# Two heads of a linear-attention scan taken together instead of one after the other

## The diff under test

`ph_attn` now projects Q and K of both heads of a group before any scan, into separate buffers, with a transpose for each K (the second on a semaphore of its own, `tp2`). `_scan` is replaced by `_scan_pair`, which goes over the blocks once and does each step for both heads before the next step. The score and output tiles in PSUM, which alternated between blocks, are now one per head; the state's increment has a PSUM tile per head. The second Q buffer and the second transposed K lie in memory that this stage leaves unused. The scores of a block now wait for their own head's masks of the block before, no longer for the state update.

```diff
-    zalloc("pad", 128)
+    zalloc("kv_bf2", 128)
+    zalloc("qkdt0b", 256)
+    zalloc("qkdt1b", 256)
+    zalloc("kbuf2", T)
...
+    c.qbuf2 = biasb[:, :]
+    c.ktbuf2 = c.sqz
...
-def _ktranspose(c, h):
+def _ktranspose(c, h, kb, ktb, tsem):
...
-    tp = em.op("sync", s["tp"],
-               lambda e: e.dma_start(ktv, c.Z("kbuf"), transpose=True), 16)
-    em.wait("vector", s["tp"], tp)
+    tp = em.op("sync", tsem,
+               lambda e, ktv=ktv, kb=kb: e.dma_start(ktv, kb, transpose=True), 16)
+    em.wait("vector", tsem, tp)
...
         _vproj(c, c.arena2, g, st)
-        for hg in range(2):
-            h = 2 * g + hg
-            _fproj(c, c.arena2, c.dram["wq"], h * 128, c.Z("qbuf"), c.Z("wq"), st, "wq_war", s["wq"])
-            _fproj(c, c.arena2, c.dram["wk"], h * 128, c.Z("kbuf"), c.Z("wk"), st, "wk_war", s["wk"])
-            kr = _ktranspose(c, h)
...
-            _scan(c, h, hg, kr)
+        _fproj(c, c.arena2, c.dram["wq"], h0 * 128, c.Z("qbuf"), c.Z("wq"), st,
+               "wq_war", s["wq"])
+        _fproj(c, c.arena2, c.dram["wk"], h0 * 128, c.Z("kbuf"), c.Z("wk"), st,
+               "wk_war", s["wk"])
+        kr0 = _ktranspose(c, h0, c.Z("kbuf"), c.Z("ktbuf"), s["tp"])
+        _fproj(c, c.arena2, c.dram["wq"], h1 * 128, c.qbuf2, c.Z("wq"), st,
+               "wq_war", s["wq"])
+        _fproj(c, c.arena2, c.dram["wk"], h1 * 128, c.Z("kbuf2"), c.Z("wk"), st,
+               "wk_war", s["wk"])
+        kr1 = _ktranspose(c, h1, c.Z("kbuf2"), c.ktbuf2, s["tp2"])
...
+        _scan_pair(c, h0, h1, kr0, kr1)
...
+def _scan_pair(c, h0, h1, kr0, kr1):
...
+            pS=c.pS[hh], pO=c.pO[hh],
+            pKV=c.pAUX[:, 0:128] if hh == 0 else c.pAUX2[:, 0:128],
...
     for j in range(NBLK):
...
+        for hh in range(2):
+            S = hh_state[hh]
+            if S["mask"] is not None:
+                em.wait("tensor", s["vc"], S["mask"])
+            for u in range(2):
+                fn = (lambda e, j=j, u=u, S=S: e.matmul(
+                    S["pS"][:, u * 256:(u + 1) * 256],
+                    S["kb"][:, j * 256 + u * 128:j * 256 + (u + 1) * 128],
+                    S["qb"][:, j * 256:(j + 1) * 256], start=True, stop=True))
...
+        for hh in range(2):
+            S = hh_state[hh]
+            em.wait("vector", s["tn"], S["sc_mm"])
+            if S["intra_mm"] is not None:
+                em.wait("vector", s["tn"], S["intra_mm"])
...
+            S["mask"] = em.op("vector", s["vc"],
+                              lambda e, S=S: e.tensor_tensor(
+                                  S["q1t"][:, 128:256], S["pS"][:, 384:512],
+                                  S["dt"][:, 0:128], ALU.mult))
...
+            em.wait("scalar", s["vc"], S["stt"] if S["stt"] is not None else S["ktr"])
+            if S["inter_mm"] is not None:
+                em.wait("scalar", s["tn"], S["inter_mm"])
+            S["kc"] = em.op("scalar", s["sc"],
+                            lambda e, S=S: e.copy(S["kvbf"], S["kvs"]))
+        for hh in range(2):
+            S = hh_state[hh]
+            em.wait("tensor", s["sc"], S["kc"])
+            em.wait("tensor", s["vc"], S["qt"])
...
+            em.qop("tensor",
+                   lambda e, j=j, S=S: e.matmul(
+                       S["pO"][:, 0:256], S["kvbf"],
+                       S["qb"][:, j * 256:(j + 1) * 256], start=True, stop=False))
...
+            S["inter_mm"] = S["intra_mm"] = c.s["tn"].n
+            em.wait("tensor", s["vc"], S["stt"] if S["stt"] is not None else S["ktr"])
...
+        for hh in range(2):
+            S = hh_state[hh]
+            em.wait("scalar", s["tn"], S["intra_mm"])
+            S["evac"] = em.op("scalar", s["sc"],
...
+            em.wait("vector", s["tn"], S["kv_mm"])
+            S["stt"] = em.opw("vector", s["vc"],
+                              lambda e, S=S: e.scalar_tensor_tensor(
+                                  S["kvs"], S["kvs"], c.CO("bd")[:, S["h"]:S["h"] + 1],
+                                  S["pKV"], ALU.mult, ALU.add))
```

More of the change, by code:

```diff
@@ L132, in build_nc @@
              "x0", "x1", "t0", "t1", "wq", "wk", "wv", "wg0", "wg1",
-             "wo", "wf", "cst", "xp4"]
+             "wo", "wf", "cst", "xp4", "tp2"]
     c.s = {nm: Sem(big, nc, "s_" + nm) for nm in names}
@@ L359, in ph_consts @@
     g(lambda e: e.memset(c.Z("qkdt1"), 0.0))
+    g(lambda e: e.memset(c.Z("qkdt1b"), 0.0))
     if _lite >= 3:
@@ L545, in _fproj @@
     st[wkey] = c.s["tn"].n
-def _ktranspose(c, h):
+def _ktranspose(c, h, kb, ktb, tsem):
     em, s = c.em, c.s
-    ktv = c.Z("ktbuf").rearrange("p (cc t) -> p cc t", cc=NCH)
+    ktv = ktb.rearrange("p (cc t) -> p cc t", cc=NCH)
     em.wait("sync", s["sc"])
@@ L560, in _ktranspose @@
         last = em.op("vector", s["vc"],
-                     lambda e, t=tile, u=u, h=h: e.tensor_scalar(
-                         c.Z("ktbuf")[:, t * 128:(t + 1) * 128],
-                         c.Z("ktbuf")[:, t * 128:(t + 1) * 128],
+                     lambda e, t=tile, u=u, h=h, ktb=ktb: e.tensor_scalar(
+                         ktb[:, t * 128:(t + 1) * 128],
+                         ktb[:, t * 128:(t + 1) * 128],
                          c.CO("kdec")[:, 2 * h + u:2 * h + u + 1], None, ALU.mult))
@@ L599, in ph_prefix @@
             _fproj(c, c.arena1, c.dram["wk"], h * 128, c.Z("kbuf"), c.Z("wk"), st, "wk_war", s["wk"])
-            kr = _ktranspose(c, h)
+            kr = _ktranspose(c, h, c.Z("kbuf"), c.Z("ktbuf"), s["tp"])
             _kv_chain(c, h, hg, kr)
@@ L607, in ph_attn @@
     for g in range(int(os.environ.get("ATTN_GROUPS", str(H // 2)))):
+        h0, h1 = 2 * g, 2 * g + 1
         _vproj(c, c.arena2, g, st)
-        for hg in range(2):
-            h = 2 * g + hg
-            _fproj(c, c.arena2, c.dram["wq"], h * 128, c.Z("qbuf"), c.Z("wq"), st, "wq_war", s["wq"])
-            _fproj(c, c.arena2, c.dram["wk"], h * 128, c.Z("kbuf"), c.Z("wk"), st, "wk_war", s["wk"])
[L613 to L618, removed]
-            _scan(c, h, hg, kr)
@@ L622, in _scan @@
-def _scan(c, h, hg, ktiles_ready):
-    em, s = c.em, c.s
[L624 to L630, removed]
+        _fproj(c, c.arena2, c.dram["wq"], h0 * 128, c.Z("qbuf"), c.Z("wq"), st,
+               "wq_war", s["wq"])
+        _fproj(c, c.arena2, c.dram["wk"], h0 * 128, c.Z("kbuf"), c.Z("wk"), st,
+               "wk_war", s["wk"])
@@ new lines, in ph_attn @@
+        kr0 = _ktranspose(c, h0, c.Z("kbuf"), c.Z("ktbuf"), s["tp"])
[4 more added lines that the diff above has]
+        kr1 = _ktranspose(c, h1, c.Z("kbuf2"), c.ktbuf2, s["tp2"])
+        if "tap_q0" in c.taps and g == 0:
+            em.barrier(c.sems)
+            tap_store(c, c.tap_dram["tap_q0"], c.Z("qbuf"))
+            tap_store(c, c.tap_dram["tap_k0"], c.Z("kbuf"))
+            tap_store(c, c.tap_dram["tap_v0"], c.vbuf)
@@ new lines, in ph_attn @@
+        _scan_pair(c, h0, h1, kr0, kr1)
+def _scan_pair(c, h0, h1, kr0, kr1):
+    em, s = c.em, c.s
+    hh_state = []
+    for hh, h in enumerate((h0, h1)):
+        hh_state.append(dict(
+            h=h,
+            qb=c.Z("qbuf") if hh == 0 else c.qbuf2,
+            kb=c.Z("kbuf") if hh == 0 else c.Z("kbuf2"),
+            ktb=c.Z("ktbuf") if hh == 0 else c.ktbuf2,
+            q0t=c.Z("qkdt0") if hh == 0 else c.Z("qkdt0b"),
+            q1t=c.Z("qkdt1") if hh == 0 else c.Z("qkdt1b"),
+            kvbf=c.Z("kv_bf") if hh == 0 else c.Z("kv_bf2"),
+            kvs=c.kvst[:, h * 128:(h + 1) * 128],
+            qdec=c.Z("qdec")[:, h * 256:(h + 1) * 256],
+            dt=c.Z("dt")[:, h * 256:(h + 1) * 256],
+            pS=c.pS[hh], pO=c.pO[hh],
+            pKV=c.pAUX[:, 0:128] if hh == 0 else c.pAUX2[:, 0:128],
+            stt=None, mask=None, evac=None, inter_mm=None, intra_mm=None,
+            ktr=kr0 if hh == 0 else kr1,
+        ))
@@ L633, in _scan @@
     for j in range(NBLK):
[L634 to L706, removed]
+        for hh in range(2):
[7 more added lines that the diff above has]
+                    S["qb"][:, j * 256:(j + 1) * 256], start=True, stop=True))
+                if u == 0:
+                    em.qop("tensor", fn)
+                else:
+                    em.op("tensor", s["tn"], fn)
+            S["sc_mm"] = c.s["tn"].n
@@ new lines, in _scan_pair @@
+        for hh in range(2):
[3 more added lines that the diff above has]
+                em.wait("vector", s["tn"], S["intra_mm"])
+            em.op("vector", s["vc"],
+                  lambda e, S=S: e.tensor_tensor(S["q0t"], S["pS"][:, 0:256],
+                                                 S["dt"], ALU.mult))
+            S["mask"] = em.op("vector", s["vc"],
+                              lambda e, S=S: e.tensor_tensor(
+                                  S["q1t"][:, 128:256], S["pS"][:, 384:512],
+                                  S["dt"][:, 0:128], ALU.mult))
+            S["qt"] = em.op("vector", s["vc"],
+                            lambda e, j=j, S=S: e.tensor_tensor(
```

(51 more changed lines are left out.)

## What the kernel has to compute

```python
B, N, H = (2, 4096, 2048); NH, HD = (16, 128); BLK = 256
qkv = silu(einsum('bnf,of->bno', x, w_qkv))      # q, k, v per head
...
def step(kv, blk):                               # one block of 256 tokens, per head
    qi, ki, vi = blk
    o_inter = einsum('bhmd,bhde->bhme', qi * q_decay, kv)
    qk = einsum('bhmd,bhnd->bhmn', qi, ki) * diag_decay
    o_intra = einsum('bhmn,bhne->bhme', qk, vi)
    kv_new = block_decay * kv + einsum('bhmd,bhme->bhde', ki * k_decay, vi)
    return (kv_new, o_inter + o_intra)
_, out = lax.scan(step, kv0, (qb, kb, vb))
```

## Baseline

| what | value |
|---|---|
| time, median of 2 runs | 3962.12 us (3935.57 to 3988.68) |
| time of the profiled execution | 3929.89 us |
| its span | 3928.3 us (cores 3868.4 to 3928.3) |
| mean granted TensorE clock of the cores | 0.777 to 0.780 |
| busy: TensorE matmul | 2183.5 us, 56% |
| busy: VectorE | 957.7 us, 24% |
| busy: ScalarE | 574.7 us, 15% |
| chain that ended last | TensorE 55%, VectorE 20%, DMA 14%, issue 5%, ScalarE 4% |

### One profiled run, no edit

The page is one execution under the profiler, slowest core; times in us unless marked ns, Lnnn a source line. Parts: engine busy times, 40 slices in busy tenths (PEclk is TensorE's granted clock), DMA queues, the critical chain, the costliest instruction groups (busy, mean ns, idle before and its releaser), DMA issues.

```text
span 3928.3 us, 31847 instructions; the slowest of 8 cores (3868.4 to 3928.3 us)
## 1 busy us (share of the span) xinstructions
PE 2183.5 (56%) x11648; PEld 1152.6 (29%) x11648; DVE 957.7 (24%) x2292; ACT 574.7 (15%) x1113; POOL 144.9 (4%) x192
## 2 busy tenths in 40 slices
PE   0066656666207767677576675178865661273075
PEld 0044434444004424344243342133322220031022
DVE  2401111111331111111111111210011115656745
ACT  3211101111221111111111111011111111101100
POOL 1000000000000000000000000100000001000000
PEclk9987878788558877788777787599987875586588
DMA  5932232222692132121421211433211114111101
GB/s 42 130 40 31 33 33 33 33 33 22 83 115 27 17 43 27 17 27 18 42 27 17 27 17 21 88 31 30 25 22 20 18 22 123 27 54 38 38 33 54
DMA packets 347993, 154.64 MB, mean 39 GB/s; under 512 B 302528, under 2 KB 335296, under 8 KB 345664
## 3 DMA queue, kind: packets, MB, share of 16 engines
q0 software_dynamic: 176928, 93.86, 18.7%
q1 hardware_dynamic: 170912, 58.75, 9.7%
HBM read 174.08 MB, written 16.78 MB: 49 GB/s over the span
## 4 chain that ended last, share of the span: by engine, by line
PE 55%; DVE 20%; DMA 14%; issue 5%; ACT 4%; DVEq 1%; POOL 0%; ACTq 0%; SPq 0%; POOLq 0%
PE pP L532 18%; PE pP L504 12%; DMA arena<-arena 8%; PE pBIG L966 7%; PE pBIG L821 7%; PE pP L781 6%; DMA arena<-x_pre 2%; DMA arena<-x_own 2%; DVE arena L561 2%; PE pBIG L640 2%; PE pBIG L675 1%; DVE arena L653 1%; PE pAUX L577 1%; DVE arena L979 1%; PE pBIG L670 1%
## 5 line engine op out<-in xcount | busy, mean ns | idle before, releaser
L532 PE MATMUL pP<-arena 128*128 128x512 bf16 x3072 | 697.5, 390 | 0.0
L504 PE MATMUL pP<-arena 128*128 128x256 bf16 x4096 | 479.5, 283 | 363.9 <-DMA arena<-wvT 363.7
L504 PEld LDWEIGHTS pP<-arena 128*128 128x128 bf16 x4096 | 415.0, 102 | 425.5 <-issue 364.3
L966 PE MATMUL pBIG<-arena 128*128 128x512 bf16 x1024 | 261.0, 422 | 378.8 <-DMA arena<-arena 283.6
L561 DVE TENSOR_SCALAR arena<-arena,cols 128x128 bf16<-128x128 bf16 x512 | 86.2, 250 | 1514.9 <-DMA arena<-arena 1514.9
L532 PEld LDWEIGHTS pP<-arena 128*128 128x128 bf16 x3072 | 307.7, 100 | 377.2 <-issue 38.4
L821 PE MATMUL pBIG<-arena 128*128 128x512 bf16 x1024 | 259.4, 421 | 157.1 <-DVE arena L864 155.4
L781 PE MATMUL pP<-arena,kvst 128*128 128x512 bf16 x1024 | 236.3, 384 | 111.8 <-ACT sigt L792 59.6
L966 PEld LDWEIGHTS pBIG<-arena 128*128 128x128 bf16 x1024 | 107.7, 106 | 532.1 <-issue 436.4
L542 ACT ACTIVATE arena<-pP 128x512 bf16<-128x512 f32 x192 | 114.8, 598 | 757.7 <-PE pP L532 757.7
L640 PE MATMUL pBIG<-arena 128*128 128x256 bf16 x256 | 75.7, 398 | 265.7 <-DVE arena L561 207.7
(11 more groups left out here) (121 smaller groups left out, 1453.1 us busy)
## 6 DMA issues: line engine op xcount, KB each, us to landing
arena<-wvT POOLq DMA_DIRECT2D x16, 1024.0 KB, 13.9
arena<-wkT POOLq DMA_DIRECT2D x32, 512.0 KB, 9.9
out<-kvst SPq DMA_DIRECT2D x16, 1024.0 KB, 3.9
arena<-x_pre POOLq DMA_DIRECT2D x16, 512.0 KB, 9.2
arena<-x_own POOLq DMA_DIRECT2D x16, 512.0 KB, 10.0
arena<-wqT POOLq DMA_DIRECT2D x16, 512.0 KB, 6.9
arena<-woT POOLq DMA_DIRECT2D x16, 512.0 KB, 23.3
kvst<-wgT POOLq DMA_DIRECT2D x16, 512.0 KB, 7.8
```

The costliest lines, as they stand in the source:

```text
L504: fn = (lambda e, ps=ps, fc=fc, tt=tt: e.matmul(ps[:, 0:256], c.fmv(xnF_arena, fc)[:, tt * 128:(tt + 1) * 128], wvv[:, fc, :], start=(fc = ...
L532: fn = (lambda e, ps=ps, fc=fc, nt=nt, w=wv: e.matmul(ps[:, :], w[:, fc, :], c.fmv(xnF_arena, fc)[:, nt * 512:(nt + 1) * 512], start=(fc = ...
L966: fn = (lambda e, ti=ti, ft=ft, kc=kc: e.matmul(c.pBIG[:, ft * 512:(ft + 1) * 512], c.qxf[:, kc * 1024 + ti * 128:kc * 1024 + (ti + 1) * 128],
```

## A guess before measuring

TensorE was taken as the last link nearly everywhere in attention, half idle in the scan's ring. Savings of 21 and 9 us a pair, times eight, give 240 us off 3929.9: 3690 us, range 3640 to 3770.

## On the chip

The kernel now needs 6.9% less time.

The kernel with the change takes 3696.71 us (median of 11 runs, 3673.72 to 3888.12); the kernel before, run beside it, takes 3983.66 us (median of 10 runs, 3935.57 to 4174.17). The ratio is 0.9313, with a 95% interval of 0.9262 to 0.9363: 6.9% faster.

What follows compares the result with a forecast made beforehand.

Steps and rivals of the forecast that it cites:

- the hidden transpose: First head's K transpose under the second head's projections: 13.2 us leave the path, less some 4 us stall, 9 us saved.
- the ring's own links: Waits between TensorE and VectorE in one scan block: 0.97, 0.97, 1.12 and 0.52, in all 3.58 us for two heads.
- The second link: In a shared scan block, VectorE does the second head's masks behind the first's, adding at most another 0.97 us.
- all 21 us of the scan's gain: Two heads sharing the scan: 29.5 us in place of 50.2 us, 21 us saved per pair of heads.
- The last link: In a scan block, from the state update on to the next mask: 0.52 us.
- 29.5 with lead and tail: Common scan of two heads: eight pairs of blocks at 3.58 us, 28.6 us, say 29.5 with lead and tail.
- a stall of 4 us: Second head's projections: TensorE fills two PSUM tiles, then stalls some 4 us while ScalarE waits for the first transpose.
- The way to a slower kernel: Lower clock in all second-head projections, scan still 50 us: 150 us lost, 4080 us; chance of over 2% slower 0.02.
- Thirty microseconds a pair: Attention stage: 21 us from the shared scan and 9 us from the first transpose, times eight pairs, 240 us.

## Looking back

### Why the prediction was right

**The main cause.** The change made the kernel 6.9% faster (ratio 0.9313, interval 0.9262 to 0.9363), and most of that comes from scanning two heads together. A block of one head goes round a ring: TensorE computes the scores, VectorE masks them, TensorE computes the output and the state's increment, VectorE updates the state, and each waits for the step before it. With a second head in the ring TensorE has matmuls to do while the first head's step is on VectorE. Two separate scans took 50.48 us, of which TensorE was busy for 25.23; a common scan at the same granted clock took 27.77 us with 21.89 us busy. The gain can be laid out in steps, each a kernel run on the chip, by the time of a pair of heads in the trace, mean of six pairs:

| kernel | a pair of heads, us | step, us |
|---|---|---|
| before: one head after the other | 162.9 | |
| both heads projected first, so that the first transpose is hidden; separate scans | 155.6 | -7.3 |
| and both heads in one scan, scores still waiting for the state update | 135.5 | -20.1 |
| and the scores' wait loosened to the masks: the change | 130.4 | -5.1 |

So sharing the ring is 20.1 of the 32.5 us, the hidden transpose 7.3 and the loosened wait 5.1. The ratios to the kernel before go the same way: 0.9811 with the early transpose and separate scans, 0.9425 with the common scan whose scores still wait for the state update, 0.9313 with all; the intervals of the last two overlap, and their order rests on the traces, in which the six-pair means of the eight cores are 134.3 to 136.4 us with that wait and 130.2 to 132.2 us in the change. Put on the kernel before by itself, the loosened wait gives a ratio of 0.9846 and a pair of 155.9 us; the common scan with the loosened wait, all transposes exposed, brings a pair to 139.0 us. Taken in that order sharing is worth 16.9 us, more than half of the 32.5 as well. The common scan also gave each head its own PSUM tiles in place of alternating ones; that was not tried apart from it.

**The time of a shared block was forecast from the ring's own links.** The forecast took 0.97 us from the first mask to the first head's state matmul (the one that multiplies Q with the state), at most another 0.97 for the second head behind it, 1.12 to the second head's state update and 0.52 to the next mask, 3.58 us in all. The trace shows 0.97, 0.80, 1.17 and 0.52, 3.46 us. The second link was a bound by VectorE's masks, and it is TensorE that sets it, by a little: the second head's state matmul starts without idle time before it, when the first head's five matmuls have been issued, 0.80 us after the first. VectorE's last multiply for the second head ends 0.22 us before that start; for the first head, where TensorE waits for VectorE, the same gap is 0.15 us. The forecast was a little long for that.

**One saving had two sources and was put down to one.** The forecast credited all 21 us of the scan's gain to two heads in the ring. The last link, 0.52 us from the state update to the next mask, was read from one of the two blocks of before whose scores (1406.07 below) do not wait for the state update; in the six others they do (1409.48), and the period from first mask to first mask is 3.27 us in place of 2.61:

```profile
1404.29 0.42 DVE L653 TENSOR_TENSOR arena<-pBIG,arena 128x256 bf16<-128x256 f32 x1 [0.84 <-PE pBIG L640]
...
1406.07 0.63 PE L640 MATMUL pBIG<-arena 128*128 128x256 bf16 x2
...
1409.48 0.58 PE L640 MATMUL pBIG<-arena 128*128 128x256 bf16 x2 [0.60 <-DVE kvst L703]
...
1410.17 0.42 DVE L653 TENSOR_TENSOR arena<-pBIG,arena 128x256 bf16<-128x256 f32 x1 [0.84 <-PE pBIG L640]
```

The first mask between them starts at 1406.90. So the loosened wait was in the sum without being named. The runs part them: 0.67 us a block for the wait, 4.13 against 3.46 us with two heads and 3.27 against 2.60 us with one. At the lower clock, two scans went from 50.5 to 32.6 us by sharing (17.9 us) and on to 27.7 us by the wait (4.8 us). The sum was right because the change brings both; sharing alone falls some 3 us short of the 21 at that clock.

**The clock gave more than the sum held.** The scan was taken at the lower level of 1.2 GHz throughout (granted clock 0.50, as in every scan before), 29.5 us with lead and tail. On the profiled core four of the eight common scans stay there and take 27.7 us, and the four others rise to the upper level and take 24.0 to 24.3 us; the mean is 25.9 us. This makes the scan's saving 50.2 - 25.9 = 24.3 us, where 21 was forecast. Of the 3.6 us below the forecast 29.5, half comes from the shorter block (eight of 3.46 us make up the whole 27.7 us, with nothing left for lead and tail), and half from the clock, whose rise the forecast did not foresee. It is the term that was furthest off.

**The hidden transpose was priced slightly too high.** Hiding the first head's transpose was to save 13.2 us less a stall of 4 us, 9 us. The stall is there, for the reason given: ScalarE waits for the transpose's semaphore before it evicts the second head's Q, TensorE fills two PSUM tiles in 6.9 us and then stands until 11.33 us have passed, 4.4 us. What the sum left out is the clock after the stall: the remaining 96 matmuls take 23.64 us at a mean granted clock of 0.88, where three quarters of 27.64 us, 20.7 us, would do at 1.00. For the first 5.6 us or so of them the clock is at 0.50, and then at 1.00; stretches of the change:

```profile
1790.05:1792.00 1.95, 1.95 (x5) 0.72 (x6) 1.91 (x12) 0.35 (x1) 0.00 (x0) 0.50 1.46 199
1792.00:1794.00 2.00, 2.00 (x6) 0.76 (x5) 0.00 (x0) 0.00 (x0) 0.00 (x0) 0.50 0.74 100
1794.00:1796.00 2.00, 2.00 (x7) 0.70 (x5) 0.00 (x0) 0.00 (x0) 0.00 (x0) 0.59 0.00 0
1796.00:1798.00 2.00, 2.00 (x11) 0.90 (x10) 0.00 (x0) 0.60 (x1) 0.00 (x0) 1.00 0.00 0
```

Before, the second head's projections also began at the lower level, behind a scan, and took 29.6 in place of 27.7 us, so about 1 us is new:

```profile
1428.50:1458.10 29.60, 29.56 (x129) 12.82 (x126) 0.35 (x1) 4.46 (x8) 1.14 (x1) 0.94 0.19 18
```

With both heads projected first and the scans left separate a pair gained 7.3 us.

**The way to a slower kernel did not come.** The forecast's strongest case against itself, 4080 us, wanted the clock to drop for all of the second head's projections and the heads to queue on VectorE, so that a common scan stays at 50 us. The clock was low for only a part of them, which cost 2.9 us and not 27.7, and VectorE, busy 17.65 of 27.77 us in a common scan, has room for both heads.

**Why the total came out so near.** Thirty microseconds a pair were forecast and 32.5 measured, 240 against 260 us. The forecast was taken off 3929.9 us, the time of the profiled execution of before, which is below every one of the 10 timed runs (3935.57 at the lowest). A start that was too low made up for a saving that was too small: 3690 us was forecast and 3696.71 measured, while the gain was 6.1% by the forecast and 6.9% by the ratio, with 6.4% to 7.4% as its interval. That the two errors met within 7 us is luck: taken off the median of 3983.66 us the same 240 us would have given 3744 us, still inside the range of 3640 to 3770. By the ratio the gain is some 274 us of 3983.66, of which the attention stage of the profiled executions shows 257 to 260; where the rest lies is not shown.

### What to carry to other kernels

When a small recurrence goes round several engines, none of them busy much over half of the time, look for a second independent recurrence to put into the same ring; here that was worth 20.1 us a pair of heads, and hiding a transpose 7.3. To price it, add up the links from one block's rows, put the second chain's share behind the first at the one engine where they queue, and the new period follows (3.58 us by that sum, 3.46 measured). Look in the same rows for blocks with two periods: 2.61 and 3.27 us here showed a wait that was stricter than the data needed (scores that waited for the state update of the block before), 4.0 us in each of 16 scans, and it could have been loosened without any sharing. Take the starting time from the middle of the timed runs, not from the one profiled.

### What the runs showed of the hardware

TensorE's granted clock rose from 0.50 (1.2 GHz) to 1.00 (2.4 GHz) within a scan, which no scan of the kernel before did: its 128 matmuls with the state took 369 to 374 ns each on every core, and those of the change as little as 269 ns. Three stretches of one scan of after, from its start, and the end of another that did not rise:

```profile
1439.75:1443.20 3.45, 2.80 (x15) 1.83 (x16) 1.90 (x7) 0.66 (x3) 0.00 (x0) 0.50 0.00 0
1443.20:1446.70 3.50, 2.57 (x19) 1.46 (x17) 2.59 (x9) 1.72 (x6) 0.00 (x0) 0.87 0.02 5
1446.70:1450.00 3.30, 1.64 (x14) 1.14 (x14) 2.50 (x9) 1.57 (x6) 0.00 (x0) 1.00 0.00 0
...
1581.80:1595.66 13.86, 10.91 (x58) 6.96 (x56) 8.97 (x32) 5.00 (x17) 0.00 (x0) 0.50 0.00 0
```

Both scans began at 0.50 after TensorE had stood idle for a transpose. Two with the same instructions went different ways: on this core the second, fourth, sixth and eighth scan rose to 1.00 and the others stayed at 0.50 to their end; on the eight cores together 25 of 64 took 24.0 to 24.4 us. It pays twice, since the V projection after a scan that rose takes 27.95 us and after one that stayed 28.9 to 29.2 us. The idle time before a scan does not decide it: on this core the scans after 8.1 to 12.0 us of idle rose and those after 13.3 to 13.5 us stayed low, but on core 0 of the same execution a scan after 14.05 us rose (0.92 over its 24.00 us), and on core 1 a scan after 11.91 us stayed at 0.50 (27.74 us). What decides was not found.

The Trainium skill, "TensorE: Matmul & The Clock Gate", section "What's actually happening", says that the throttled state is the default and that activity releases it. The traces agree as far as they go: with one head in the scan, 12.60 of 25.10 us busy, the clock was never above 0.50; with two, 21.9 of 27.7 us busy at that level, it rose in half of the scans on this core. That the activity is not sufficient by itself is shown by the other half.
